# Causal mask written into PSUM by ScalarE, keys transposed in the queries' bank, and a new order of steps, in a perceiver block

### Which function is being tuned?

```
x = x + xattn(layernorm(x), ctx)            # softmax(x ctxT) ctx, no scale
x = x + attn(layernorm(x), Wq_down, ..., Wc)
    q, k, v = low-rank projections of x, rope on half of each head of q and k
    scores = q kT / sqrt(32); scores = where(causal, scores, -inf)
    y = softmax(scores) v ; y @ Wc
x = x + ffn(layernorm(x), Wr, A, Bw)        # top 2 of 8 experts, rank 64
```

### Which lines change?

ScalarE copies the mask into banks 0 to 2 of `bank_self` ahead of the self scores (`a`, three steps a batch), and the scores accumulate on it; bank 3 keeps its mask matmul. The transposed keys go to the bank of the transposed queries instead of `bank_self0`, once ScalarE has copied the queries out. The last batch's expert product, sum and store go in two halves, in two banks. The order strings of all engines are new; of these the repeated part is shown.

```diff
--- before.py
+++ after.py
@@ -34,6 +34,9 @@
 
 WIDE = NB - 2
 
+
+SEEDED = 3
+
 WARM, WARM_EARLY = 22, 11
 
 LOW_BY = "dddpdddpdddpdddp"
@@ -41,40 +44,41 @@
 
 
...
 ROUND = {
-    "pe": "eSsTTVtVTtvVVvTttVVvQvVyVSoSSSnfSpgppSrmrS",
-    "act": "gHrvHHHqkHuHEETExxTmxHmHETxHmmTHQHyHHHnHHfr",
-    "dve": "aLGLgMrQrivLMmLLeMNsTszLsThsLhcTcLhThcclLyLRXLoMnfL",
-    "pool": "1vLLL23rLr+",
-    "sp": "PPPPPOPxPPPPEPPPPPP",
+    "pe": "vVyVSoSSSnSfpgSpprmSreSsTTVtTtVVvVvtTtVVvQ",
+    "act": "HHHQyHHHHnfHrHgrHaavqHHkuaHEETxExTmxHmTxEHmHTm",
+    "dve": "TssLzThLhcTcLhThccLlyLRXLoMnLfaLGQLgrMirLLvmMLeMNss",
+    "pool": "31rLr+LvLL2",
+    "sp": "PPPPxPPPPEPPPPPPPOP",
 }
 ROUNDS = 12
...
@@ -207,6 +211,7 @@
         ctx_high, cross_exp, probT_high, q_high = sem("ctx_high"), sem("cross_exp"), sem("probT_high"), sem("q_high")
         tok_high, rope_copied, v_top, v_mid = sem("tokens_high"), sem("rope_copied"), sem("v_top"), sem("v_mid")
         qT_ready, kT_ready, self_exp, p_high = sem("qT_ready"), sem("kT_ready"), sem("self_exp"), sem("p_high")
+        last_ffn, seeded = sem("last_ffn"), sem("seeded")
         third_copied, gate_exp, w_high = sem("third_copied"), sem("gate_exp"), sem("weights_high")
 
         dve_step = sem("vector_step")
@@ -239,6 +244,8 @@
 
         out_bank = lambda b: bank_s[0] if b >= WIDE else bank_b[2]
         expert_bank = lambda b: bank_s[1] if b >= WIDE else bank_b[3]
+
+        parts = lambda b: [slice(0, D)] if b < NB - 1 else [slice(0, D // 2), slice(D // 2, D)]
         every_fourth = lambda ap, j: ap.rearrange("p (g j d) -> p g j d", g=HG, j=4)[:, :, j, :]
 
 
@@ -286,11 +293,12 @@
                                   ).then_inc(experts_B_landed, 16)
 
             def store(b):
-                go.wait_ge(summed, b + 1)
-                eng.dma_start(out[b], xn3[:, :]).then_inc(stored, 16)
+                for i, n in enumerate(parts(b)):
+                    go.wait_ge(summed, b + i + 1)
+                    eng.dma_start(out[b, :, n], xn3[:, n]).then_inc(stored, 16)
 
             in_order("sp", {"P": piece, "x": tokens, "E": experts, "O": store})
-            eng.wait_ge(stored, 16 * NB)
+            eng.wait_ge(stored, 16 * (NB + 1))
 
 
 
@@ -403,28 +411,27 @@
                 go.wait_ge(roped, 2 * b + j + 1)
                 if j == 0:
                     go.wait_ge(tok_low, 2 * b + 1)
-                bank = bank_t if j == 0 else bank_b[0]
-                transpose4(bank[:, :], chunks(qk[:, j, :])).then_inc(rope_turned, 1)
+                else:
+                    go.wait_ge(qT_ready, b + 1)
+                transpose4(bank_t[:, :], chunks(qk[:, j, :])).then_inc(rope_turned, 1)
 
             def self_scores(b):
+                go.wait_ge(qT_ready, b + 1)
+                go.wait_ge(kT_ready, b + 1)
+                go.wait_ge(seeded, SEEDED * (b + 1))
                 go.wait_ge(mask_ready, 2)
-                go.wait_ge(kT_ready, b + 1)
-                go.wait_ge(qT_ready, b + 1)
-                go.wait_ge(rope_parts, 2 * b + 2)
-                go.wait_ge(v_rest, b + 1)
                 if b > WIDE:
                     go.wait_ge(y_moved, 4 * b)
                 elif b:
                     go.wait_ge(summed, b)
-                for j in range(4):
-                    eng.matmul(bank_b[j][:, :].rearrange("p (g t) -> p g t", g=HG), ident_b[:, :],
-                               mask_b[:, :].unsqueeze(1).to_broadcast([P, HG, T]), start=True, stop=False)
+                eng.matmul(bank_b[3][:, :].rearrange("p (g t) -> p g t", g=HG), ident_b[:, :],
+                           mask_b[:, :].unsqueeze(1).to_broadcast([P, HG, T]), start=True, stop=False)
                 for g in range(HG):
                     cols = slice(g * T, (g + 1) * T)
                     for j in range(4):
                         rows = slice(j * DH, (j + 1) * DH)
                         last = eng.matmul(bank_b[j][:, cols], qT[rows, cols], kT[rows, cols], start=False,
-                                          stop=g == HG - 1)
+                                          stop=g == HG - 1, skip_group_check=j < 3)
                 last.then_inc(self_scored, 1)
 
             def turn_self(k):
@@ -485,7 +492,14 @@
             def experts_out(b):
                 go.wait_ge(mid_scaled, b + 1)
                 go.wait_ge(experts_B_landed, 32 * (b + 1))
-                eng.matmul(expert_bank(b)[:, :], midT[:, :], yb[:, :], start=True, stop=True).then_inc(ffn_raw, 1)
+                for i, n in enumerate(parts(b)):
+                    if i:
+                        go.wait_ge(attended, b + 1)
+                    last = eng.matmul((expert_bank, out_bank)[i](b)[:, n], midT[:, :], yb[:, n], start=True, stop=True)
+                    if b == NB - 1:
+                        last.then_inc(last_ffn, 1)
+                if b < NB - 1:
+                    last.then_inc(ffn_raw, 1)
 
             def keep_busy(k):
                 go.wait_ge(ident_landed, 16)
@@ -583,7 +597,17 @@
                 go.wait_ge(rope_turned, 2 * b + 2)
                 if b:
                     go.wait_ge(self_scored, b)
-                eng.activation(kT[:, :], bank_b[0][:, :], ACT.Copy).then_inc(kT_ready, 1)
+                eng.activation(kT[:, :], bank_t[:, :], ACT.Copy).then_inc(kT_ready, 1)
+
+            def mask_seed(k):
+                b, j = divmod(k, SEEDED)
+                go.wait_ge(const_landed, 16)
+                if j < 2:
+                    go.wait_ge(rope_parts, 2 * b + j + 1)
+                else:
+                    go.wait_ge(v_rest, b + 1)
+                eng.activation(bank_b[j][:, :].rearrange("p (g t) -> p g t", g=HG),
+                               mask.unsqueeze(1).to_broadcast([P, HG, T]), ACT.Copy).then_inc(seeded, 1)
 
             def self_exps(k):
                 j = k % 4
@@ -633,7 +657,7 @@
             eng.dma_start(const[:, :], const_t).then_inc(const_landed, 16)
             in_order("act", {"H": high_part, "Q": query, "E": exps, "T": prob_high, "W": weight_high,
                              "n": normed_high, "r": rope_copy, "v": value_top, "u": value_middle, "q": query_out,
-                             "k": key_out, "x": self_exps, "m": self_high, "y": y_high, "f": third_copy,
+                             "k": key_out, "a": mask_seed, "x": self_exps, "m": self_high, "y": y_high, "f": third_copy,
                              "g": gate_exps, "A": last_expert})
 
 
@@ -860,9 +884,13 @@
                                   ALU.mult).then_inc(mid_scaled, 1)
 
             def sum_out(b):
-                go.wait_ge(ffn_raw, b + 1)
                 go.wait_ge(residual, b + 1)
-                eng.tensor_tensor(xn3[:, :], expert_bank(b)[:, :], x1_of(b), ALU.add).then_inc(summed, 1)
+                for i, n in enumerate(parts(b)):
+                    if b < NB - 1:
+                        go.wait_ge(ffn_raw, b + 1)
+                    else:
+                        go.wait_ge(last_ffn, i + 1)
+                    eng.tensor_tensor(xn3[:, n], (expert_bank, out_bank)[i](b)[:, n], x1_of(b)[:, n], ALU.add).then_inc(summed, 1)
 
             eng.memset(powm[:, :], -0.5).then_inc(powm_set, 1)
             in_order("dve", {"b": mask_copies, "L": low_part, "Q": first_statistics, "z": first_norm, "l": query_low, "M": move_scores,
```

More of the change, by code:

```diff
@@ L43 @@
 FIRST = {
[L44 to L49, removed]
+    "pe": "DDDDDDQWSSWWSSSSWWSSWWTWTVVTWWDVVTDWWDQVVVVDDSSnSppprSSrSsSStTtVTVvTtVTvvVtVQVvVyVSoSSSnSfpgpprS"
+          "mSreSsTTVTttVvtV",
+    "act": "HHHHQWHHWHHHWHWWHEWEHTWHETWWTEWHHTWHWWHWHHQHnHrHaHrvqHaukaHHHxHExTmEEmxTHEmTHxHHT",
+    "dve": "LLQzLlWLMLLWMWMWWLMNLQWTLWWTLTWWzLbTLWWWLWLlRXnLaQzLrMLvrMLLsMsMNLThsLhsTcLhTLcLThccL",
+    "pool": "1LL1LL21rLrLv",
+    "sp": "PPPxPPPPPPPPPPPPPxPPPPPPPPPPPPPPPPPPPPPxPPPPPPPPPPPPPPPPPPPxPEPPOPPPPPPP",
 }
 SKIP = {
[5 rows of a table removed]
[5 rows of a table added]
 }
 ROUND = {
-    "pe": "eSsTTVtVTtvVVvTttVVvQvVyVSoSSSnfSpgppSrmrS",
-    "act": "gHrvHHHqkHuHEETExxTmxHmHETxHmmTHQHyHHHnHHfr",
-    "dve": "aLGLgMrQrivLMmLLeMNsTszLsThsLhcTcLhThcclLyLRXLoMnfL",
-    "pool": "1vLLL23rLr+",
-    "sp": "PPPPPOPxPPPPEPPPPPP",
+    "pe": "vVyVSoSSSnSfpgSpprmSreSsTTVtTtVVvVvtTtVVvQ",
[3 more added lines that the diff above has]
+    "sp": "PPPPxPPPPEPPPPPPPOP",
 }
@@ L66 @@
 LAST = {
[L67 to L77, removed]
+    "pe": "vVyVSoSSSnSfpgpSpmSrerSsTTVttVVTVvtvTVtVvQvVyVSoSSnSSfpgppSrSSrmeTsTVVttTVvVtTVvtQvvVVyVSonSSpSf"
+          "pgSSSSpTrmreTVsVTtTVtVtvVvtVvQvVVySSonSSfpSSgrppSSmreTsTVtTtVVTtvtvVVvVvVyVonDppfrprgsDttvtmtvvv"
+          "eyDoDDDfgDDDDDme",
+    "act": "HHHQyHHHHnHfgrHHarvqHaHkuaHEETExTxmHmxTxEHHTmmHQHHyHHHnHHfrHargHHaqvHkuaHEETxxETmEHmHTxxmTHmHQHH"
+           "yHHHnHfrgHHarHvqaHakHHEEETExxuTHmmTxHxHmTHmQHHyHHHnHfHragHraHHvaqHkuHEETxxTExHmmTExmHHTmHQHHHyHn"
+           "HHfgrHHarHaqvHauHEkHTEETxxHHmmxTEHTxmmHHQHyHHHnHfrrHHagHaHHEEvTqEuTkaEHHxHxmxmTTHxmHHmHQyHHHnHHf"
+           "rqHHgrHavaHaHEkETETxxmxuHmETxHHmTmynrfaqravkaguxxmxmxmmyfgA",
```

(5 more changed lines are left out.)

### What did one profiled run look like?

The page is one execution under the profiler, slowest core; times in us unless marked ns, Lnnn a source line. Parts: engine busy times, 40 slices in busy tenths (PEclk is TensorE's granted clock), DMA queues, the critical chain, the costliest instruction groups (busy, mean ns, idle before and its releaser), DMA issues.

```text
span 809.9 us, 13705 instructions
## 1 busy us (share of the span) xinstructions
PE 776.7 (96%) x4848; PEld 628.2 (78%) x4848; DVE 653.0 (81%) x1329; ACT 518.6 (64%) x959; POOL 264.5 (33%) x182
## 2 busy tenths in 40 slices
PE   8999999999999999999999999999999999999986
PEld 7988787877878787887878787787878778777764
DVE  5557897979889797988889797988979789888662
ACT  4654947668494856758495766948486584848250
POOL 2123224342433334333424334243233423224210
PEclk9999999999999999999999999999999999999998
DMA  8886566574757667575757667475756655645011
GB/s 328 296 297 231 186 237 216 182 231 158 236 181 235 185 216 223 151 243 179 234 182 230 205 187 238 156 223 185 244 182 212 203 185 192 235 132 168 1 39 41
DMA packets 63443, 159.65 MB, mean 197 GB/s; under 512 B 22288, under 2 KB 22544, under 8 KB 63376
## 3 DMA queue, kind: packets, MB, share of 16 engines
q1 hardware_dynamic: 62336, 158.10, 60.8%
q10 hardware_dynamic: 1040, 0.69, 0.3%
HBM read 154.57 MB, written 4.19 MB: 196 GB/s over the span
## 4 chain that ended last, share of the span: by engine, by line
PE 81%; DVE 9%; ACT 5%; issue 2%; DMA 2%; POOL 0%; ACTq 0%; DVEq 0%; SPq 0%
PE bank_self L309 7%; PE bank_self L311 7%; PE bank_self L310 7%; PE bank_scores L339 7%; PE bank_scores L336 7%; PE bank_scores L337 7%; PE bank_cross_out L362 6%; PE bank_cross_out L365 6%; PE bank_cross_out L363 6%; PE bank_self L302 4%; PE bank_transposed L302 4%; PE bank_scores L302 3%; PE bank_self L426 2%; PE bank_self L376 2%; PE bank_self L420 2%
## 5 line engine op out<-in xcount | busy, mean ns | idle before, releaser
L513 ACT ACTIVATE ctx_high<-ctx_raw 128x1024 fp32r<-128x1024 f32 x256 | 268.5, 1080 | 34.8 <-PE bank_scores L339 21.0
L890 POOL TENSOR_TENSOR ctx_low<-ctx_raw,ctx_high 128x1024 fp32r<-128x1024 f32 x64 | 162.5, 2539 | 317.7 <-ACT ctx_high L513 317.6
L668 DVE TENSOR_TENSOR ctx_low<-ctx_raw,ctx_high 128x1024 fp32r<-128x1024 f32 x192 | 238.5, 1252 | 12.9 <-ACT ctx_high L513 12.5
L362 PE MATMUL bank_cross_out<-ctx_high,cross_probT_high 128*128 128x512 f32 x256 | 109.2, 427 | 10.1 <-DVE cross_probT_low L716 10.0
L336 PE MATMUL bank_scores<-ctx_high,cross_qT_high 128*128 128x512 f32 x256 | 107.5, 420 | 0.0
L365 PE MATMUL bank_cross_out<-ctx_low,cross_probT_high 128*128 128x512 f32 x256 | 101.2, 395 | 0.0
L339 PE MATMUL bank_scores<-ctx_low,cross_qT_high 128*128 128x512 f32 x256 | 100.6, 393 | 0.0
L363 PE MATMUL bank_cross_out<-ctx_high,cross_probT_low 128*128 128x512 f32 x256 | 100.6, 393 | 0.0
L337 PE MATMUL bank_scores<-ctx_high,cross_qT_low 128*128 128x512 f32 x256 | 99.9, 390 | 0.0
L309 PE MATMUL bank_self<-wqkv_high,tokensT_high 128*128 128x512 f32 x192 | 76.4, 398 | 0.5 <-DVE tokensT_low L752 0.5
L595 ACT ACTIVATE self_scores<-bank_self,self_max 128x128 f32<-128x128 f32 x256 | 73.4, 422 | 2.5 <-DVE self_max L779 2.5
(11 more groups left out here) (132 smaller groups left out, 1528.3 us busy)
## 6 DMA issues: line engine op xcount, KB each, us to landing
ctx_raw<-ctxT SPq DMA_DIRECT2D x128, 512.0 KB, 4.0
ctx_raw<-ctxN SPq DMA_DIRECT2D x128, 512.0 KB, 4.4
ctx_raw<-wdT SPq DMA_DIRECT2D x12, 512.0 KB, 6.0
x_in<-x SPq DMA_DIRECT2D x16, 256.0 KB, 5.5
out<-x_normed_third SPq DMA_DIRECT2D x16, 256.0 KB, 5.3
expert_A<-expA SPq DMA_DIRECT2D x31, 128.0 KB, 3.2
expert_B<-expB SPq DMA_DIRECT2D x31, 128.0 KB, 3.0
ctx_raw<-wc SPq DMA_DIRECT2D x2, 512.0 KB, 5.9
```

What stands on the lines that cost most here:

```text
L362: eng.matmul(bank_o[:, :], ph, vh, start=g == 0 and tile == 0, stop=False)
L513: eng.activation(hi[:, n % SPLIT, :], raw[:, slot, :], ACT.Copy).then_inc(ctx_high, 1)
L668: eng.tensor_tensor(lo[:, n % SPLIT, :], raw[:, C_PLACE[n] % RAW, :], f32(hi[:, n % SPLIT, :]), ALU.subtract).then_inc(low_dve, 1)
L890: eng.tensor_tensor(lo[:, n % SPLIT, :], raw[:, C_PLACE[n] % RAW, :], f32(hi[:, n % SPLIT, :]), ALU.subtract).then_inc(low_pool, 1)
```

### How long did it take before?

| | before |
|---|---|
| time, median of 3 | 809.31 us |
| profiled execution, its own time | 811.91 us |
| its span in the profile | 809.9 us |
| TensorE matmul (PE) busy | 776.7 us, 96% |
| TensorE weight load (PEld) busy | 628.2 us, 78% |
| VectorE (DVE) busy | 653.0 us, 81% |
| ScalarE (ACT) busy | 518.6 us, 64% |
| GpSimd (POOL) busy | 264.5 us, 33% |
| chain that ended last | PE 81%, DVE 9%, ACT 5%, issue 2%, DMA 2% |

### What was expected?

The prediction took TensorE, busy 96% of the span, as the bound. It summed 2.4 (rounds) + 2.5 (other batches) + 1 (split output) + 1 (reordered start and end) = 6.9 us, so 802.4 us, range 797.0 to 807.5 us.

### What happened to the run time?

The kernel now needs 1.2% more time.

The change makes the kernel slower: 820.27 us (median of 4 runs, 815.52 to 821.40) against 809.14 us, a ratio of 1.0117 with a 95% interval of 1.0094 to 1.0141. The profiled execution took 821.25 us. Ratios here are taken over all runs (the two medians alone would give 1.0138), and a difference in us between two kernels is the difference of their ratios times 809 us.

What follows compares the result with a forecast made beforehand.

Steps and rivals of the forecast that it cites:

- The removed masks lie in a wait, so a round gains only about 0.2 us: Between last score matmul and first value matmul, once a round: gain about 0.2 us, 12 rounds 2.4 us.
- Four batches outside the rounds can win up to 0.7 us each, and the reordered start and end 1 us more: Batches with a different order: say 2.5 us won in all; reordered start and end may give 1 us more.
- Mask copies and the shared key bank cost little: ScalarE: 48 mask copies, about 0.6 us each, 29 us in all, mostly run ahead; keys behind queries cost little.
- The split output saves about 1 us at the end: Kernel end: split shortens the 0.69 us sum and may shorten the 2.09 us matmul pair, about 1 us.
- The strongest way to the slower side, copies late on ScalarE in every round, 815 us: Every round: late mask and key copies, self scores wait about 1 us beyond the seam, 815 us; slower given 0.08.

### Why was the prediction wrong?

It forecast 802.4 us, faster by 0.9%; the kernel became 1.2% slower.

The main cause is the new order of steps at the start and the end of the kernel. With all masks still on TensorE, the old kernel in the new order took 819.27 us (1.0131 of before), and with the new order in its middle rounds alone 808.24 us (0.9971): the new start and end cost 1.6%, 13 us. In the changed kernel, start and end put back into the old order gave 812.41 us (1.0027) where the change has 1.0117, 7.3 us; the start alone gave back some 3.2 us of it (1.0077, its interval of 1.0052 to 1.0103 overlaps that of the change). The mask copies and the key bank cost between nothing and 0.7%, by the order in which they run.

- **"The removed masks lie in a wait, so a round gains only about 0.2 us": right in size, but the new order wins the same wait without them.** A round went from 46.27 to 45.99 us. In the old order the removed masks pay as forecast: from the last score matmul to the first value matmul it took 4.56 us before (410.45 to 415.01), and 4.37 us with one mask matmul in the order of before. In the new order it takes 4.39 us with four mask matmuls and 4.38 us with one, and the old kernel with the new order in its middle runs a round in 46.00 us too. Before, the masks waited for the sum of the experts, which ended at 410.73 us; in the new order they start right behind the scores (407.48 us, the last score matmul at 407.24), and the wait is gone already. The two savings are one and do not add. What TensorE no longer does there it waits for: its waits for the exponential rose from 0.2 to 7.2 us in all.
- **"Four batches outside the rounds can win up to 0.7 us each, and the reordered start and end 1 us more": this step failed.** It added 3.5 us for parts whose new order had been read in no row. They lost: up to the first transposition of the third batch's probabilities the trace is 4.6 us longer, and from that of the twelfth batch on 7.2 us, most of it idle time of TensorE (11.1 us where it was 6.7, and 24.2 where it was 18.1). A term without a row should have had a sign of either kind and a wide range.
- **What was lost there, as far as shown.** At 88.73 and 706.02 us a VectorE operation on SBUF began 0.03 and 0.10 us after a GpSimd operation and took 3.40 and 2.42 us, where its like take 1.22 and 0.29 us. TensorE idled 1.39 and 2.04 us for what followed and then ran at a granted clock of 0.50 for 5 us and of 0.57 in the mean of 4. The order makes these collisions: the old kernel in the new order has both (2.76 and 2.46 us), the change with the old start alone has only the second (1.22 and 2.43 us), and with start and end old neither is there (1.22 and 0.29 us). With two waits on GpSimd that put its operation behind, the two durations fell to 1.21 and 0.29 us and the kernel took 816.38 us (1.0084), 2.7 us less than the change, which is not clear of the noise. The page SBUF — State Buffer of the Trainium skill (SBUF: two separate sides) says that the port pair which VectorE and GpSimd share is locked for a whole instruction, for VectorE operations with two SBUF inputs as well. The traces agree: 706.02 + 2.42 us is 0.15 us after the GpSimd operation's end (705.92 + 2.37), while in the run with the two waits an operation with one input in PSUM took 0.69 us, as elsewhere, in the midst of a GpSimd operation of 2.35 us. The rest of the loss at both ends is the order's, by the runs that put it back. Its largest piece in the end is read from the waits: TensorE waits 4.8 us in five places for VectorE's remainder of the self probabilities, the 2.04 us among them, as it does in the old kernel in the new order; with the old end it waits 0.6 to 0.7 us once. In the start it waits 2.8 us for the exponential, 2.1 us for the remainder of the cross probabilities and 1.3 us longer for the transfer of the identity (5.2 against 3.9); before, the start has neither of the first two. No run took these waits apart.
- **"Mask copies and the shared key bank cost little": right in the new order alone.** With start and end in the old order they cost 0.56% (1.0027 against 0.9971), with waits of 1.2 to 1.6 us for the query copy, the key copy and the third mask copy. The old order with them throughout took 815.89 us (1.0068). In the new order throughout they cost nothing that can be measured (1.0117 against 1.0131, the intervals overlap).
- **"The split output saves about 1 us at the end": about half of that.** From the last scaled middle, which the last expert product reads, to the end of the span it takes 4.4 us (814.84 to 819.2) where it took 5.3 us (804.57 to 809.9). But before, that end ran at a granted clock of 0.50, and the old kernel with the new order in its middle, without the split, takes 4.4 us there too, at 1.00. At like clocks the split saves about 0.5 us: 5.3 against 4.8 us at 0.50 (before, and the change with start and end old), 4.4 against 3.9 us where the last products run at 1.00 (that old kernel, and the change with the old start alone).
- **The strongest way to the slower side, copies late on ScalarE in every round, 815 us, was near in time and wrong in cause.** In the changed kernel the rounds did not slow down. Late copies are what the change meets in the old order, where TensorE waits 4.2 us for the query copy and the kernel took 815.89 us.

### What carries over to other kernels?

Work removed from the busiest engine is worth only what the chain of latency around it lets through: measure the distance between the two operations that enclose it. Here removing three mask matmuls took it from 4.56 to 4.37 us in the old order and left it at 4.4 us in the new one. When a change brings a new order of all steps, the order is a change of its own; run the old code in the new order, and the new code in the old one, before anything is credited to the code. And cut both traces at the same step: a gain per round and a loss at the ends add up to one number that shows neither.

### What was not expected of the hardware?

- The VectorE operation that started 0.03 us behind a GpSimd operation took 3.40 us; with the GpSimd operation held back behind it, it took 1.21. GpSimd pays as well when it comes second: in a round of the changed kernel a GpSimd remainder that started at 434.09 us, 0.12 us behind a VectorE remainder of 1.22 us, took 3.36 us where 2.35 is usual. Its busy time is 303 us in the three kernels run with the new order throughout and 264.5 us before, for the same 182 instructions.
- Idle times of TensorE that are each short can be followed by the lower clock. In the changed kernel it waited 1.33, 0.37 and 1.39 us between 88 and 93 us and ran the next 5 us at a granted clock of 0.50, with 0.43 us from one matmul to the next where it is 0.23 at 1.00. In each round it waits 0.36 and 0.71 us within 2.1 us of time, and the clock stays at 1.00.
